# New orders for all engines, and the last gated product in two halves, in a cross-attention and feed-forward kernel

### Which function is being tuned?

```python
def xattn(x, ctx, pos):                      # 32 heads of 16
    q, (k, v) = x @ Wq, split(ctx @ Wkv)
    q, k = axial_rope(q, pos), axial_rope(k, pos)
    w = softmax(q @ k.T / sqrt(16))
    return (w @ v) @ Wout + bout

def ffn(x):                                  # 1408 wide inside
    w_gu, w_down = dequant_fp4(...)          # one scale per 128 inputs and output
    gate, up = split(x @ w_gu.T)
    y = (silu(gate) * up) @ w_down.T
    return y / sqrt(mean(y * y) + 1e-6)

x = x + xattn(layernorm(x), ctx, pos)
x = x + ffn(layernorm(x))
```

### Which lines change?

It moves statements in the lists of all five engines (transfers, GpSimd, ScalarE, VectorE, TensorE), without adding or dropping any. In the last round of the feed-forward stage it computes the gated product and the high and low parts of h in two halves of 256 tokens, with a semaphore `last_gated` of its own for the second half; the low parts of the two halves stand in slots 5 and 7 of VectorE's list, where the whole one stood in slot 7, and the down products of the first two token tiles wait for the first half only. Cut to its core; the lists go on in the same manner:

```diff
@@ -43,7 +43,7 @@
 LAG = 21
 BANKS = 3
 TINY = 1e-20
-LAST_LOW_AT = 7
+LAST_LOW_AT = 5, 7
 SQUARE_AFTER, ADD_AFTER = 1, 5
 RATIO_ROWS = (KI - 1) * DIM // 64
...
@@ -278,73 +278,71 @@
                 sp.dma_start(c.bout[:, :], A_bout.rearrange("(a n) -> a n", a=1).broadcast_to([P, DIM])).then_inc(
                     sem.bout_loaded, 16)
 
-            load_x(0)
+            load_key_weights(0)
             load_positions()
             load_ctx(0)
+            load_x(0)
+            load_key_weights(1)
             load_query_weights(0)
-            load_key_weights(0)
-            load_key_weights(1)
             load_query_weights(1)
             load_query_weights(2)
             load_query_weights(3)
             load_value_weights(0)
             load_x(2)
             load_x(1)
+            load_out_weights(0)
+            load_piece(0)
+            load_gate_up_scales()
             load_value_weights(1)
-            load_gate_up_scales()
+            spread_ones(1)
+            load_out_weights(1)
+            load_bias()
             load_ctx(1)
-            load_out_weights(0)
-            load_out_weights(1)
-            load_ratios()
             load_out_weights(2)
-            load_piece(0)
-            load_x(3)
-            spread_ones(1)
             spread_k_high(0)
             spread_k_low(0)
             spread_q_high(0)
             spread_q_low(0)
-            load_out_weights(3)
             load_ctx(3)
-            load_bias()
             load_ctx(2)
+            load_x(3)
+            load_x(4)
             spread_ones(0)
-            load_x(4)
-            load_x(5)
             spread_q_high(1)
             spread_q_low(1)
             spread_k_high(1)
...
@@ -456,66 +456,66 @@
 
                 pool.memset(tmp.lower[:, :], 1.0).then_inc(sem.lower_set, 1)
 
-            set_ones()
+            constants()
             set_values()
             ctx_lo(0)
-            constants()
             rstd(0)
             value_weight_low(0)
             rope_add_k(0)
+            rstd(1)
+            rope_add_q(0)
             value_weight_low(1)
-            rope_add_q(0)
-            rstd(1)
             rstd(2)
             ctx_lo(1)
+            rope_add_q(1)
             out_weight_low(0)
-            rope_add_q(1)
             rope_add_k(1)
             rstd(3)
+            ctx_lo(2)
+            rope_add_q(2)
             out_weight_low(1)
+            rope_add_k(2)
             out_weight_low(2)
...
@@ -642,148 +642,148 @@
 
 
             ctx_hi(0)
+            weight_high(K_PARTS[0])
             sine_tables()
-            weight_high(K_PARTS[0])
             weight_high(K_PARTS[1])
             weight_high(Q_PARTS[0], SOFTMAX_SCALE)
+            x_hi(0)
             weight_high(Q_PARTS[1], SOFTMAX_SCALE)
-            x_hi(0)
             weight_high(Q_PARTS[2], SOFTMAX_SCALE)
             weight_high(Q_PARTS[3], SOFTMAX_SCALE)
             weight_high(V_PARTS[0])
+            k_hi(0)
             weight_high(V_PARTS[1])
-            k_hi(0)
+            weight_high(O_PARTS[0])
             q_hi(0)
             x_hi(1)
-            weight_high(O_PARTS[0])
+            ctx_hi(1)
+            weight_high(O_PARTS[1])
+            exponential_table()
             v_copy(0)
-            weight_high(O_PARTS[1])
-            weight_high(O_PARTS[2])
-            ctx_hi(1)
             q_hi(1)
             row_high(0, 0)
             k_hi(1)
-            weight_high(O_PARTS[3])
...
@@ -1012,23 +1012,23 @@
             normalise(0)
             key_weight_low(1)
             query_weight_low(0)
+            x_lo(0)
             query_weight_low(1)
-            x_lo(0)
             query_weight_low(2)
             query_weight_low(3)
             rope_k(0)
-            rope_q(0)
             stats(1)
             mean_variance(1)
-            stats(2)
+            rope_q(0)
             k_lo(0)
             normalise(1)
+            gate_up_ratios()
+            q_lo(0)
+            stats(2)
             mean_variance(2)
-            q_lo(0)
-            stats(3)
-            gate_up_ratios()
             x_lo(1)
             spread_nibbles(0)
+            join_signs(0)
             rope_q(1)
             maxima(0, 0)
             rope_k(1)
@@ -1036,185 +1036,185 @@
             q_lo(1)
             row_low(0, 0)
             normalise(2)
-            mean_variance(3)
             maxima(0, 2)
             k_lo(1)
+            x_lo(2)
             maxima(0, 3)
-            x_lo(2)
             row_low(0, 1)
...
@@ -1360,31 +1360,31 @@
 
 
 
+            x_transpose(0)
             keep_busy(16)
-            x_transpose(0)
             k_project(0)
             q_project(0, 0)
             q_project(0, 1)
             k_transpose(0)
             keep_busy(20)
+            q_transpose(0)
             keep_busy(9)
-            q_transpose(0)
+            x_transpose(1)
             v_project(0)
-            x_transpose(1)
-            keep_busy(12)
             q_project(1, 0)
             q_project(1, 1)
             k_project(1)
             scores(0, 0)
             q_transpose(1)
             scores(0, 1)
+            keep_busy(12)
             keep_busy(6)
             shift_turn(0, 0)
             k_transpose(1)
             scores(0, 2)
+            x_transpose(2)
             keep_busy(13)
             scores(0, 3)
-            x_transpose(2)
             v_project(1)
             shift_turn(0, 1)
...
@@ -1427,113 +1427,113 @@
             x_transpose(4)
             v_project(3)
             scores(2, 3)
+            turned(2, 0)
             values_half(1, 1)
+            shift_turn(2, 1)
             q_project(4, 0)
-            shift_turn(2, 1)
             q_project(4, 1)
-            turned(2, 0)
+            turned(2, 1)
             scores(3, 0)
             k_project(4)
-            turned(2, 1)
+            values_half(2, 0)
+            q_transpose(4)
             scores(3, 1)
-            q_transpose(4)
-            values_half(2, 0)
             turned(2, 2)
+            out_project(1, 0)
             shift_turn(3, 0)
             k_transpose(4)
-            out_project(1, 0)
             out_project(1, 1)
+            scores(3, 2)
             turned(2, 3)
-            scores(3, 2)
             x_transpose(5)
             v_project(4)
+            values_half(2, 1)
...
@@ -1653,6 +1653,7 @@
         self.nc, self.sem, self.c, self.w, self.b, self.ps, self.norm, self.out = nc, sem, c, w, b, ps, norm, out
         self.tiles = tiles
         self.chunks = tiles // CHUNK
+        self.final = self.chunks - 1, KI - 1
 
         self.step_at = {4 * s + (KD - 1) * g: (s, g) for s in range(2 * KI * self.chunks) for g in range(KD)}
         self.counts, acts, dves = {}, 0, 0
@@ -1728,11 +1729,12 @@
 
 
 
-    def h_low(self, engine, m, i):
-
-        sem, b = self.sem, self.b
-        engine.wait_ge(sem.hhi_done, KI * m + i + 1)
-        engine.tensor_tensor(b.h[1][i % RING][:, :], b.gated[i % RING][:, :], b.h[0][i % RING][:, :].bitcast(F32),
+    def h_low(self, engine, m, i, half=0):
+
+        sem, b, last = self.sem, self.b, (m, i) == self.final
+        at = slice(256 * half, 256 * half + 256) if last else slice(0, CHUNK * P)
+        engine.wait_ge(sem.hhi_done, KI * m + i + 1 + half)
+        engine.tensor_tensor(b.h[1][i % RING][:, at], b.gated[i % RING][:, at], b.h[0][i % RING][:, at].bitcast(F32),
                              ALU.subtract).then_inc(sem.hlo_done, 1)
 
     def rrms(self, pool, m, j):
@@ -1750,7 +1752,7 @@
     def pool_round(self, pool, m, i):
         prev, cur, more = self.stages(m)
         for x, s, g, down in self.steps(m, i):
-            if s is not None and s % 2 == 1 and g == KD - 1 and self.parts(s)[0:2] != (self.chunks - 1, KI - 1):
+            if s is not None and s % 2 == 1 and g == KD - 1 and self.parts(s)[0:2] != self.final:
                 self.h_low(pool, *self.parts(s)[0:2])
             tile = self.tile_after(m, i, x, SQUARE_AFTER)
             if tile and cur:
@@ -1789,7 +1791,14 @@
             act.wait_ge(sem.qr_done, self.tiles)
 
         wait(act, sem.down_done, CHUNK * (KI * m + i - RING + 1))
-        act.activation(b.h[0][i % RING][:, :], b.gated[i % RING][:, :], ACT.Copy).then_inc(sem.hhi_done, 1)
+        if (m, i) != self.final:
+            act.activation(b.h[0][i % RING][:, :], b.gated[i % RING][:, :], ACT.Copy).then_inc(sem.hhi_done, 1)
+            return
+        for half in range(2):
+            if half:
+                act.wait_ge(sem.last_gated, 1)
+            at = slice(256 * half, 256 * half + 256)
+            act.activation(b.h[0][i % RING][:, at], b.gated[i % RING][:, at], ACT.Copy).then_inc(sem.hhi_done, 1)
 
     def square(self, act, m, j):
 
@@ -1845,8 +1854,15 @@
         x = self.b.gated[i % RING][:, :]
         self.taken(dve, s - 1, KD - 1)
         dve.wait_ge(self.sem.product_done, self.counts[s, KD - 1][0])
```

(212 more changed lines are left out.)

225 lines of the change are left out of this document (110 added, 115 removed).

### Where does the old version spend its time?

How to read it: one execution, slowest core, us unless ns; L and a number is a source line. 1 busy time by engine, 2 the same in 40 slices (tenths; PEclk the granted TensorE clock), 3 DMA queues, 4 the chain that set the end, 5 groups by cost and what they waited for, 6 DMA issues and landing times.

```text
span 300.6 us, 5721 instructions; the slowest of 8 cores (297.8 to 300.6 us)
## 1 busy us (share of the span) xinstructions
PE 281.0 (93%) x2068; PEld 220.9 (73%) x2068; DVE 244.3 (81%) x427; ACT 195.0 (65%) x318; POOL 97.8 (33%) x111
## 2 busy tenths in 40 slices
PE   1699899999999999999999999999999999999983
PEld 1497687767787787777776778877788788888852
DVE  4766758789999999999989649888887497777785
ACT  4723234655556575446669987788778888778754
POOL 5273365191521725045101142142113333113110
PEclk9999789999999999999999999999999999999999
DMA  5966871447364451805103740000000030000003
GB/s 121 312 236 155 236 149 28 139 134 197 102 177 95 143 158 51 196 19 162 46 4 86 170 180 2 0 0 3 1 0 2 0 140 0 2 0 0 3 0 140
DMA packets 16540, 26.96 MB, mean 90 GB/s; under 512 B 3008, under 2 KB 5120, under 8 KB 16512
## 3 DMA queue, kind: packets, MB, share of 16 engines
q1 hardware_dynamic: 16512, 26.59, 32.1%
HBM read 11.52 MB, written 2.12 MB: 45 GB/s over the span
## 4 chain that ended last, share of the span: by engine, by line
PE 81%; DVE 7%; SPq 3%; DMA 3%; issue 2%; POOL 1%; ACT 1%; DVEq 0%; ACTq 0%
PE scores L1916 9%; PE scores L1918 9%; PE misc_b L1231 8%; PE misc_c L1231 7%; PE turned L1944 6%; PE misc_a L1231 6%; PE scores L1303 5%; PE av_ps L1343 5%; PE turned L1325 5%; PE misc_a L1916 4%; PE misc_a L1918 4%; PE av_ps L1944 3%; PE misc_b L1944 3%; SPq L168 3%; DMA wkv_raw<-in_L_xattn_Wkv 2%; PE misc_c L1242 2%
## 5 line engine op out<-in xcount | busy, mean ns | idle before, releaser
L1769 ACT ACTIVATE scores<-scores,gu_scale_columns 128x512 f32<-128x512 f32 x75 | 48.9, 661 | 15.8 <-PE scores L1918 15.8
L1735 POOL TENSOR_TENSOR h<-gated,h 128x512 fp32r<-128x512 f32 x21 | 27.1, 1288 | 83.4 <-ACT h L1792 83.4
L1916 PE MATMUL scores<-zT,w_gu 128*128 128x512 f32 x120 | 47.9, 399 | 0.5 <-DVE scores L1839 0.4
L1918 PE MATMUL scores<-zT,w_gu 128*128 128x512 f32 x120 | 47.0, 391 | 0.0
L592 ACT ACTIVATE et<-turned 128x1024 f32<-128x1024 f32 x32 | 32.7, 1021 | 19.1 <-PE turned L1325 19.1
L913 DVE TENSOR_REDUCE shift<-scores 128x8 f32<-128x1024 f32 x32 | 38.8, 1214 | 3.7 <-PE scores L1303 3.6
L1858 DVE TENSOR_TENSOR turned<-turned,ratio 128x512 f32<-128x512 f32 x40 | 27.6, 693 | 5.1 <-PE turned L1944 4.8
L1916 PEld LDWEIGHTS scores<-zT,w_gu 128*128 128x128 f32 x120 | 22.5, 187 | 8.8 <-DVE scores L1839 1.2
L1769 ACT ACTIVATE misc_a<-misc_a,gu_scale_columns 128x512 f32<-128x512 f32 x35 | 23.1, 661 | 6.1 <-PE misc_a L1918 6.1
L1231 PE MATMUL misc_a<-wkv,cT 128*128 128x512 f32 x96 | 26.2, 408 | 0.7 <-POOL cT L404 0.7
L1231 PE MATMUL misc_c<-wq,xT 128*128 128x512 f32 x96 | 24.3, 401 | 1.9 <-DVE wq L836 1.3
(11 more groups left out here) (147 smaller groups left out, 578.6 us busy)
## 6 DMA issues: line engine op xcount, KB each, us to landing
kstack<-kT SPq DMA_DIRECT2D x48, 128.0 KB, 3.2
qstack<-qT SPq DMA_DIRECT2D x48, 128.0 KB, 2.9
ratio<-down_ratios SPq DMA_DIRECT2D x5, 512.0 KB, 8.8
x_all<-in_x SPq DMA_DIRECT2D x8, 256.0 KB, 4.8
out<-x_all SPq DMA_DIRECT2D x8, 256.0 KB, 2.0
packed<-in_L_ffn_gate_up_packed SPq DMA_DIRECT2D x5, 256.0 KB, 3.2
ctx<-in_ctx SPq DMA_DIRECT2D x8, 128.0 KB, 3.4
wq_raw<-in_L_xattn_Wq SPq DMA_DIRECT2D x4, 256.0 KB, 7.1
```

Of the source, the lines that this page charges most:

```text
L1735: engine.tensor_tensor(b.h[1][i % RING][:, :], b.gated[i % RING][:, :], b.h[0][i % RING][:, :].bitcast(F32), ALU.subtract).then_inc(sem.hl ...
L1769: act.activation(self.bank(s), self.bank(s), ACT.Copy, scale=self.scale(s, g)).then_inc(self.sem.act_scaled, 1)
L1916: self.nc.tensor.matmul(self.bank(s), w.gu[:, g, column:column + P], zT[1][:, g, :], start=(g == 0), stop=False, skip_group_check=True)
L1918: self.nc.tensor.matmul(self.bank(s), w.gu[:, g, column:column + P], zT[0][:, g, :], start=False, stop=True, skip_group_check=True).then_i ...
```

### How long did it take before?

| quantity | value |
|---|---|
| time, median of three | 303.63 us |
| profiled execution: time | 302.34 us |
| profiled execution: span of the slowest core (core 1) | 300.6 us |
| spans of the eight cores | 297.8 to 300.6 us |
| granted TensorE clock, core 1; other cores | 0.987; 0.996 to 0.999 |
| TensorE matmul busy | 281.0 us (93%) |
| VectorE busy | 244.3 us (81%) |
| ScalarE busy | 195.0 us (65%) |
| GpSimd busy | 97.8 us (33%) |
| chain that ended last: TensorE, VectorE, DMA issue by SyncE, DMA | 81%, 7%, 3%, 3% |

### What was expected?

TensorE was taken as the bound, busy for 20.00 of 20 us from 80 to 100 us at full clock. The terms gave 303.6 - 1.0 - 0.8 + 0.2 = 302.0 us, stated as 302.2 us for the uncertain start, range 300.0 to 304.3 us.

### Did it help?

Run time went down by 1.0%.

| | before | after |
|---|---|---|
| time, median of four runs each | 303.79 us | 301.32 us |
| ratio of the runs | | 0.990 (0.9862 to 0.9938) |
| profiled execution: time | 302.34 us | 301.03 us |
| its slowest core: span | 300.6 us (core 1) | 299.2 us (core 5) |
| its cores: median span, lowest and highest | 298.6, 297.8 to 300.6 us | 298.4, 297.8 to 299.2 us |

The account below looks back on a forecast made before the run.

Parts of the forecast that it names:

- the start: Start of the kernel: key weights issued first and their high part taken ahead of the sine tables, 1.0 us faster.
- the attention stage: From 80 to 100 us TensorE has no gap to fill; new orders can only open one, 0.2 us lost.
- one low part can be done in the idle time: At the start, one 0.69 us low part of the key weights fits into VectorE's 1.96 us of idle time.
- the rest comes through to the first scores unchanged: Spreads after the start are issued one after another, so what remains of the 1.0 us gain reaches the first scores.
- a possible part loss: At the start, x arrives later and sixteen dummy transposes stand behind the transpose of x; part of 1.0 us may go.
- The end: Wait from the gated product to the last down product: 1.85 in place of 2.6 us, 0.8 us faster.
- the strongest way to a slower kernel: TensorE starved in attention, or idle at the start until its clock falls: 3 us lost, 304.8 us; slower, chance 0.18.

### Why was the prediction right in its number and wrong in its reasons?

The forecast was 302.2 us (300.0 to 304.3), faster with a chance of 0.6; measured were 301.32 us against 303.79, 2.5 us or 1.0% less. Sign and range held. But two of its terms, the start and the attention stage, missed, and the cause of most of the gain was not among its terms, so that the total came out near is luck.

**The main cause.** The time is that of the slowest of eight cores, and before the change that was a core whose TensorE clock had fallen from 2.4 to 1.2 GHz for a while: in 46 of 48 compared executions on three chips its mean clock was 0.990 or less. In the profiled executions of the old orders these falls lie between 32 and 62 us and last 3.4 to 10 us. On one of the chips the slowest core ended at 302.9 us, an undisturbed one (mean clock above 0.995) at 298.5, an excess of 4.4 us. With the change the excess is 0.85 us (299.55 against 298.7). TensorE has repeated waits under 1 us from 30 to 35 us, and the longest, 0.5 to 0.9 us for VectorE's maxima between the second scores of tile 0 and the transpose of the shifts, either stood ahead of the fall or kept the engine idle inside it. The change moved 12 dummy transposes into that wait. Moving these 12 alone brought the cores with a mean clock of 0.990 or less from 73 of 168 to 2 of 56, the slowest core from 302.9 to 301.3 us and the kernel to 0.992 of before; taking them out of the changed kernel brought such cores back, 20 of 28. The other new orders removed most of the falls that stayed: 16 of 56 cores were still at 0.993 or less with the 12 moved alone, 1 of 64 with all the orders and the last product whole, and that kernel took 0.994 of before although its undisturbed cores were 1.0 us longer. Which of the other moves does this was not isolated. Nor is the clock all: with the transpose of x ahead of the first 16 dummies, the 12 moved and the last product in halves, and all else in the old order, only 2 of 64 cores were at 0.990 or less, but undisturbed cores ended 1.85 us later and the kernel took 1.000 of before. The Trainium skill, TensorE: Matmul & The Clock Gate, "What's actually happening", says that this clock has a low and a full level, chosen by how busy the engine has been. The traces agree with the two levels: windows of 0.50 and 1.00, and the same 13 dummies in 3.04 and 1.64 us.

**The start, forecast 1.0 us faster, was 1.5 us slower to the first scores.** The step "one low part can be done in the idle time" held: on core 2 of both profiled executions x is transposed at 10.24 in place of 11.27 us. What failed is "the rest comes through to the first scores unchanged". The 16 dummies behind the transpose, which the forecast named as a possible part loss, are on the chain for 2.84 us and put the k projection from 11.98 to 13.92 us, and q is transposed at 21.30 in place of 21.40 us: all of the gain is gone. With these 16 put back ahead of the transpose the undisturbed cores ended 1.1 us sooner than those of before, where those of the change end as before did (298.7 against 298.5 us on another chip). The 1.5 us came behind that, by the trace and not by a run of its own: the steps of the gate-up ratios, now ahead of the low part of q, put that from 22.66 to 23.79, and TensorE waits 1.68 us for it with the value projection of tile 0 (1.64 us) still to do, which before stood ahead of that wait.

**The attention stage, forecast 0.2 us lost for lack of gaps.** On one undisturbed core the first to the last attention scores take 119.5 us in place of 121.2. This is no clean gain: the last gate-up product of that core still starts 0.9 us later (287.4 against 286.5), so that 0.6 us of the 1.5 lost at the start are won back up to there. And new gaps did open, as the forecast feared: from 120 to 140 us TensorE of that core is idle for 1.0 us, before for 0.2. What failed is to read the stage from one stretch, 80 to 100 us; the gaps that mattered lay before 60 us.

**The end, forecast 0.8 us, was 0.73 us**, from 2.60 to 1.87 us between the gated product and the last down products, where 1.85 was forecast. With the old lists and the last product in halves it is not seen in the time (1.000, 0.996 to 1.004), since there a fallen core always ends last; undisturbed cores ended 0.4 us sooner. With the new lists the kernel took 0.994 of before with the last product whole and 0.990 with it in halves, on two chips, and undisturbed cores ended at 299.5 and 298.7 us.

**The clock.** The forecast had a fall of the clock only as the strongest way to a slower kernel, 3 us. The row with 0.66 on the slowest core, beside seven cores at 0.996 and above, was the row that priced the gain: that core ended 2 us after the median core. The total came out near because two misses have opposite signs: 3.5 us of excess less, which went unforeseen, and a start that was forecast some 2.5 us too early to the first scores. They come from different chips and cores and are no exact sum.

### What carries over to other kernels?

Where the time is the maximum over cores, compare the median core with the slowest before any sum: here the two differed by 4.4 us, more than all terms of the forecast together. If the slowest core shows a lower granted clock, look on TensorE's timeline for what stood before the fall, and put dummy work into waits that exist anyway: moving the 12 dummies cost an undisturbed core 0.35 us, and adding 12 there with the old ones kept cost 0.25 us and gave 0.994 of before. Dummies ahead of real work that is already waiting are another matter: 16 of them took back the whole microsecond that earlier weights had given.

### What did the runs show of the hardware?

- The clock can fall behind waits that are each short. On core 1 of before these were 0.35, 0.36 and 0.30 us between 29 and 33 us, while core 2 of the same execution had waits of 0.78 and 0.82 us there and did not fall. Cores of the same program and execution differed: 1 of 8 fell there in the profiled execution before, 3 of 8 in that of the kernel with only the last product in halves.
- The mean granted clock of a core misses work at the low level before the clock's first change. In the changed kernel with its first 16 dummies put back ahead of the transpose of x, core 2 has a clock of 1.000, yet its first k projection takes 2.91 us for six matmuls, against 1.64 us in the changed kernel.
- What a fall costs depends on where it lies. In that same kernel core 3 is recorded at the low level from 8 to 15 us, where TensorE also waits for weights, and ends at 297.9 us, as late as four cores without such a record (297.3 to 297.9). In the kernel before, cores with a mean clock of 0.990 or less ended at 302.0 us, 3.5 us later than undisturbed ones; the fall seen in its profile began at 33 us.
